# The 64-tap filter of a gated delta-rule block: banded products on TensorE instead of lag pieces and VectorE taps, and the 32-block merge issued in turn

### What is the reference?

```python
q = shortconv(hidden @ q_proj_w.T, q_conv_w)     # k and v likewise: 4-tap causal convolution, SiLU
...
# per head, in chunks of 32 tokens; kb = k * beta, v = v * beta
A = jnp.where(tri, 0.0, -jnp.einsum('bhncd,bhned->bhnce', kb, k))
for i in range(1, chunk):
    upd = jnp.einsum('...k,...kj->...j', A[..., i, :], A[..., :, :i])
    A = A.at[..., i, :i].add(upd)
inv = A + jnp.eye(chunk)
u = inv @ v
w = inv @ kb
def step(S, xs):
    attn = jnp.where(strict, 0.0, qi @ jnp.swapaxes(ki, -1, -2))
    u_adj = ui - wi @ S
    out_i = qi @ S + attn @ u_adj
    S = S + jnp.swapaxes(ki, -1, -2) @ u_adj
    return (S, out_i)
...
# v_direct = v; two causal filters per channel (fir_short_w: 5 taps, fir_long_w: 64 taps) run over it.
# Statistics of the four branches (short, long, delta, v) feed a small gate network, whose softmax
# weighs the branches; then a norm per head, o_proj, layer norm, residual, and a second gated block.
```

### Which lines change?

The filter becomes 256 products of a band of weights with windows of v: for one channel, a 96x32 band matrix (built on the host from the 64 taps, 3.1 MB, loaded by one DMA) times the 96-token windows of 16 blocks of 32 tokens. The windows are gathered from the token-major v by 12 DMAs, and the channel's 16 columns are read from them with a stride of 256 elements. Four channels go at a time, on four column tiles. The result lies with tokens on partitions; ScalarE copies it, and 64 further products with columns of the identity bring it back to channels on partitions, from where ScalarE copies it to its place. All pieces and taps leave the merge and the scan. The token-major copy of v and the query squares move ahead, and the GpSimd scaling of the token-major v waits for the window DMAs. The merge of the 32-token blocks issues its three positions in turn (one product of each, for 16 blocks, then for the other 16), and one wait of each half covers all three.

```diff
-SHIFTS = P // CH
-LAGS = KL // SHIFTS
-REPW = 528
+QUADS = P // CH
+TB = CH
+NB = WIN // TB
+WB = TB + KL
+CHANNELS = 64
+WINDOWS = WB // TB * QUADS
...
-FIR_PE = 11
-FIR_PIECES = HALVES * FIR_PE
-FILL = (4, 1, 1, 0, 1, 2, 2, 0, 2, 1, 0, 2, 0)
 CLOCK = (0, 0, 0, 1, 3, 1, 5)
-FIR_SCAN = (1, 1, 2, 0, 1, 3, 3, 3)
-FIR_AFTER = (1, 6)
-TAPS_EARLY, TAPS_MERGE, TAPS_SCAN = 7, 2, 4
...
-        rep = ca.take(2 * SHIFTS, REPW)
+        vwin = ca.take(NB, D)
...
+            sp.dma_start(band[0:WB, :], fir_band).then_inc(s["band_loaded"], 16)
+
+
+            sp.wait_ge(s["vtok_raw"], NPAIR)
+            for a in range(WB // TB):
+                for q in range(QUADS):
+                    n0 = (q + 2 - a) % QUADS
+                    t0 = (QUADS * TW - 2 + a + n0) // QUADS
+                    sp.dma_start(vwin[TB * a:TB * (a + 1), n0::QUADS, :], vtok[TB * q:TB * (q + 1), t0:t0 + TW, :]
+                                 ).then_inc(s["win_loaded"], 16)
...
-            pool.wait_ge(s["loaded_a"], 16 * NA)
-            pool.wait_ge(s["loaded_const"], 64)
-            pool.tensor_tensor(wdiag.rearrange("p g j m -> p (g j) m"), eye32.unsqueeze(1).to_broadcast([P, P, CH]),
-                               firdiag_s[:, :].unsqueeze(2).to_broadcast([P, P, CH]), ALU.mult).then_inc(s["wdiag_ready"], 1)
...
             pool.wait_ge(s["kn_ready"], 1)
+            pool.wait_ge(s["win_loaded"], 16 * WINDOWS)
...
+            pe.wait_ge(s["v_ready"], HALVES)
+            for n in range(NPAIR):
+                pe.wait_ge(s["ktok_ready"], NPAIR)
+                if n >= 2:
+                    pe.wait_ge(s["vtok_raw"], n - 1)
+                by_token(2 + n % 2, n, vT, "vtok_psum")
...
-            def filter_pieces(count):
-
-                for f in range(fir_done[0], min(fir_done[0] + count, FIR_PIECES)):
-                    hf, j = f // FIR_PE, f % FIR_PE
-                    if j == 0:
-                        pe.wait_ge(s[f"rep_loaded{hf}"], 16 * SHIFTS * SHIFTS)
-                        pe.wait_ge(s["wdiag_ready"], 1)
-                        pe.wait_ge(s["qprod_ready"], KC * HALVES)
-                    if hf == 1 and j == 0:
-                        pe.wait_ge(s["hp_ready"], 4)
-                        pe.wait_ge(s["qss_ready"], 2)
-                    for q in range(SHIFTS):
-                        g = hf * SHIFTS + q
-                        mm = pe.matmul(bank(7 - hf)[CH * q:CH * (q + 1), :], wdiag[:, g, j, :],
-                                       rep[:, g, LAGS - 1 - j:LAGS - 1 - j + WIN], start=(j == 0), stop=(j == FIR_PE - 1))
-                    if j == FIR_PE - 1:
-                        mm.then_inc(s["fir_psum"], 1)
-                    fir_done[0] = f + 1
...
-            def blocks(base, rows_in, rows_out, lhs, rhs, done):
-                for th in range(NTH):
-                    mm = pe.matmul(psum[rows_out, 512 * base + th * CH:512 * base + (th + 1) * CH], lhs(th, rows_in), rhs(th, rows_in),
-                                   start=True, stop=True)
-                    if th % (NTH // 2) == NTH // 2 - 1:
-                        mm.then_inc(s[done], 1)
+            def thirds(products, done, ready):
+
+                for half_ in range(2):
+                    if ready:
+                        pe.wait_ge(s[ready + ("_lo", "_hi")[half_]], 3)
+                    for th in range(NTH // 2 * half_, NTH // 2 * (half_ + 1)):
+                        for base, rows_in, rows_out, lhs, rhs in products:
+                            mm = pe.matmul(psum[rows_out, 512 * base + th * CH:512 * base + (th + 1) * CH], lhs(th, rows_in),
+                                           rhs(th, rows_in), start=True, stop=True)
+                    mm.then_inc(s[done], 1)
+
+            def filter_bands():
+
+                pe.wait_ge(s["band_loaded"], 16)
+                pe.wait_ge(s["win_loaded"], 16 * WINDOWS)
+                pe.wait_ge(s["hp_ready"], 4)
+                pe.wait_ge(s["qss_ready"], 2)
+                for c in range(CHANNELS):
+                    for g in range(QUADS):
+                        mm = pe.matmul(bank(6, 2)[CH * g:CH * (g + 1), NB * c:NB * (c + 1)], bands[0:WB, CHANNELS * g + c, :],
+                                       vwin[0:WB, :, CHANNELS * g + c], start=True, stop=True)
+                    if c % (CHANNELS // 2) == CHANNELS // 2 - 1:
+                        mm.then_inc(s["fir_psum"], 1)
+
+            def unmix_bands():
+
+                pe.wait_ge(s["ybt_ready"], 2)
+                for hf in range(HALVES):
+                    for n in range(NB):
+                        for e in range(2):
+                            g = 2 * hf + e
+                            mm = pe.matmul(bank(6 + hf)[DH * e:DH * e + DH, n * TB:(n + 1) * TB], ybt[:, :, n],
+                                           ident[:, CH * g:CH * (g + 1)], start=True, stop=True)
+                    mm.then_inc(s["unmix_psum"], 1)
 
             q0, q1, q2, q3 = (slice(CH * g, CH * (g + 1)) for g in range(4))
-            filter_pieces(FILL[12])
+            query_squares()
+            filter_bands()
+            unmix_bands()
             pe.wait_ge(s["g_ready"], 2 * NPAIR)
             pe.wait_ge(s["vtok_raw"], NPAIR)
             pe.wait_ge(s["xc_ready"], 1)
-            blocks(4, q3, q2, lambda th, r: gram[r, th, 2 * CH:3 * CH], lambda th, r: xc[r, th, :], "p32_psum")
-            filter_pieces(FILL[3])
             pe.wait_ge(s["mc_ready"], 1)
-            blocks(2, q0, q1, lambda th, r: gram[r, th, CH:2 * CH], lambda th, r: mc[r, th, :], "p32_psum")
-            filter_pieces(FILL[4])
-            blocks(0, q1, q0, lambda th, r: gram[r, th, 0:CH], lambda th, r: xc[r, th, :], "p32_psum")
-            filter_pieces(FILL[5])
-            query_squares()
-            pe.wait_ge(s["p32c"], 2)
-            blocks(4, q2, q2, lambda th, r: mc[r, th, :], lambda th, r: pc[r, th, :], "x32_psum")
-            filter_pieces(FILL[6])
-            pe.wait_ge(s["p32b"], 2)
-            blocks(2, q1, q1, lambda th, r: xc[r, th, :], lambda th, r: pc[r, th, :], "x32_psum")
-            filter_pieces(FILL[7])
-
-
+            thirds(((4, q3, q2, lambda th, r: gram[r, th, 2 * CH:3 * CH], lambda th, r: xc[r, th, :]),
+                    (2, q0, q1, lambda th, r: gram[r, th, CH:2 * CH], lambda th, r: mc[r, th, :]),
+                    (0, q1, q0, lambda th, r: gram[r, th, 0:CH], lambda th, r: xc[r, th, :])), "p32_psum", None)
+            thirds(((4, q2, q2, lambda th, r: mc[r, th, :], lambda th, r: pc[r, th, :]),
+                    (2, q1, q1, lambda th, r: xc[r, th, :], lambda th, r: pc[r, th, :]),
+                    (0, q0, q0, lambda th, r: mc[r, th, :], lambda th, r: pc[r, th, :])), "x32_psum", "p32")
...
-                filter_pieces(FIR_SCAN[t])
...
+            for w in range(2):
+                act.wait_ge(s["fir_psum"], w + 1)
+                act.activation(ybt[:, w * CHANNELS // 2:(w + 1) * CHANNELS // 2, :].rearrange("p c n -> p (c n)"), bank(6 + w), ACT.Copy
+                               ).then_inc(s["ybt_ready"], 1)
+            for hf in range(HALVES):
+                act.wait_ge(s["unmix_psum"], hf + 1)
+                act.activation(long_[:, hf, 1:], bank(6 + hf), ACT.Copy).then_inc(s["long_ready"], 1)
...
+            act.wait_ge(s["p32_psum"], 2)
+            for b, q in ((4, q2), (2, q1), (0, q0)):
+                act.activation(pc[q, hi], second(b, q), ACT.Copy).then_inc(s["p32_hi"], 1)
+            act.activation(m64[q0, :, 0:CH], mc[q0], ACT.Copy).then_inc(s["mdiag"], 1)
...
-            taps = [(LAGS * n + j, hf) for n in range(SHIFTS) for j in range(FIR_PE, LAGS) for hf in range(HALVES)]
-            taps_done = [0]
-
-            def filter_taps(count):
-                for i in range(taps_done[0], min(taps_done[0] + count, len(taps))):
-                    lag, hf = taps[i]
-                    src, tap, dst = vT[:, hf, WIN - lag:L - lag], firnat_s[:, hf, KL - 1 - lag:KL - lag], long_[:, hf, 1:]
-                    if i < HALVES:
-                        dve.wait_ge(s["v_ready"], HALVES)
-                        dve.tensor_scalar(dst, src, tap, None, ALU.mult).then_inc(s["fir_step"], 1)
-                    else:
-                        dve.wait_ge(s["fir_step"], i - 1)
-                        dve.scalar_tensor_tensor(dst, src, tap, dst, ALU.mult, ALU.add).then_inc(s["fir_step"], 1)
-                    taps_done[0] = i + 1
...
-            filter_taps(TAPS_EARLY)
-            for i, (b, q, done) in enumerate(((4, q2, "p32c"), (2, q1, "p32b"), (0, q0, "p32a"))):
-                dve.wait_ge(s["p32_psum"], 2 * i + 1)
-                dve.tensor_copy(pc[q, lo], first(b, q)).then_inc(s[done], 1)
-                filter_taps(TAPS_MERGE)
+            dve.wait_ge(s["p32_psum"], 1)
+            for b, q in ((4, q2), (2, q1), (0, q0)):
+                dve.tensor_copy(pc[q, lo], first(b, q)).then_inc(s["p32_lo"], 1)
...
-            def long_sum(hf):
-
-                dve.wait_ge(s["fir_psum"], hf + 1)
```

(110 more changed lines are left out.)

### Where does the old version spend its time?

One profiled execution on the slowest core, in us unless ns is written; L12 is line 12 of the kernel. 1 busy time (PEld: TensorE's weight loads), 2 busy tenths in 40 slices (PEclk: granted clock), 3 DMA queues, 4 the chain that ended last, 5 costly groups with the idle time before them and its releaser, 6 DMA issues.

```text
span 253.5 us, 4682 instructions; the slowest of 8 cores (250.5 to 253.5 us)
## 1 busy us (share of the span) xinstructions
PE 208.8 (82%) x1909; PEld 135.8 (54%) x1909; DVE 173.4 (68%) x386; ACT 86.8 (34%) x158; POOL 90.6 (36%) x75
## 2 busy tenths in 40 slices
PE   2889869899449999999359999889996976887990
PEld 1254445485147595767255966565463645553870
DVE  2538989999999502899988366363245792699474
ACT  2246743966311002000301021425697821000320
POOL 3368097499200009999800000000000067244011
PEclk9999965999955555755555999999999996897998
DMA  3992000343200000000000000000000000000001
GB/s 101 242 177 87 4 3 3 74 108 91 72 1 3 3 0 1 3 3 0 0 3 0 0 3 0 3 0 3 0 3 0 1 3 0 0 0 3 0 20 62
DMA packets 7654, 6.82 MB, mean 27 GB/s; under 512 B 2513, under 2 KB 6482, under 8 KB 7634
## 3 DMA queue, kind: packets, MB, share of 16 engines
q1 hardware_dynamic: 7634, 6.53, 10.2%
HBM read 3.84 MB, written 0.52 MB: 17 GB/s over the span
## 4 chain that ended last, share of the span: by engine, by line
PE 53%; DVE 35%; issue 4%; DMA 3%; ACT 2%; POOL 1%; SPq 0%; POOLq 0%; DVEq 0%
DVE long L1375 8%; PE psum L612 7%; DVE regB L1331 6%; PE psum L670 6%; PE psum L518 5%; DVE regB L1336 5%; DMA xt<-x 3%; PE psum L856 3%; PE psum L733 3%; PE psum L833 3%; PE psum L501 2%; PE psum L739 2%; PE psum L775 2%; PE psum L898 1%; PE psum L713 1%
## 5 line engine op out<-in xcount | busy, mean ns | idle before, releaser
L1375 DVE SCALAR_TENSOR_TENSOR long<-vT,firnat_s,long 128x512 f32<-128x512 f32 x38 | 42.6, 1177 | 0.1
L477 POOL TENSOR_TENSOR ktok<-ktok,short 128x512 f32<-128x512 f32 x2 | 2.2, 1092 | 78.9 <-ACT ktok L1188 78.9
L612 PE MATMUL psum<-regA,regF 128*32 128x512 f32 x176 | 30.3, 808 | 0.0
L518 PE MATMUL psum<-hT,wkvq_s 128*128 128x512 f32 (+1 forms) x48 | 21.4, 602 | 0.5 <-ACT regB L1036 0.5
L1331 DVE TENSOR_TENSOR regB<-regB 128x60 f32<-128x60 f32 (+36 forms) x52 | 17.0, 361 | 0.3
L670 PE MATMUL psum<-regB,regC 32*32 32x32 f32 x192 | 10.4, 236 | 7.1 <-DVE regB L1344 7.1
L518 PEld LDWEIGHTS psum<-hT,wkvq_s 128*128 128x128 f32 x48 | 9.9, 231 | 11.3 <-issue 9.9
L670 PEld LDWEIGHTS psum<-regB,regC 32*32 32x32 f32 x192 | 10.2, 151 | 9.7 <-issue 9.7
L1261 DVE SCALAR_TENSOR_TENSOR regA<-psum,conv_s,regA 128x512 f32<-128x512 f32 (+3 forms) x18 | 12.0, 744 | 4.6 <-ACT regA L1015 4.6
L1336 DVE TENSOR_TENSOR regB<-regB 128x60 f32<-128x60 f32 (+36 forms) x52 | 13.4, 292 | 0.3
L387 POOL TENSOR_TENSOR rq<-rq,tiny 128x16 f32<-128x16 f32 (+1 forms) x2 | 0.4, 205 | 29.7 <-ACT rq L1092 29.7
(11 more groups left out here) (263 smaller groups left out, 486.2 us busy)
## 6 DMA issues: line engine op xcount, KB each, us to landing
regA<-vT SPq DMA_DIRECT2D x32, 65.9 KB, 2.0
xt<-x SPq DMA_DIRECT2D x2, 512.0 KB, 5.9
wkvq_s<-wkvq SPq DMA_DIRECT2D x3, 256.0 KB, 6.7
out<-regA SPq DMA_DIRECT2D x4, 128.0 KB, 1.8
w1h_s<-w1h SPq DMA_DIRECT2D x1, 256.0 KB, 4.6
w1s_s<-w1s SPq DMA_DIRECT2D x1, 256.0 KB, 5.2
wo_s<-wo SPq DMA_DIRECT2D x1, 256.0 KB, 5.6
wr_s<-w_r SPq DMA_DIRECT2D x1, 256.0 KB, 6.2
```

What stands on the lines that cost most here:

```text
L518: mm = pe.matmul(dst, wkvq_s[:, n, c, hf * P:(hf + 1) * P], hT[:, c, lo:lo + width], start=(c == 0), stop=(c == 1))
L612: mm = pe.matmul(bank(7 - hf)[CH * q:CH * (q + 1), :], wdiag[:, g, j, :], rep[:, g, LAGS - 1 - j:LAGS - 1 - j + WIN], start=(j == 0), stop ...
L1375: dve.scalar_tensor_tensor(dst, src, tap, dst, ALU.mult, ALU.add).then_inc(s["fir_step"], 1)
```

### How fast was the old version?

| what | value |
|---|---|
| time, median of 3 | 256.08 us (255.41 to 257.77) |
| span of the profiled execution (slowest core) | 253.5 us |
| TensorE busy | 208.8 us (82%) |
| VectorE busy | 173.4 us (68%) |
| ScalarE / GpSimd busy | 86.8 us / 90.6 us |
| filter pieces on TensorE (L612), x176 | 30.3 us busy |
| filter taps on VectorE (L1375), x38 | 42.6 us busy, mean 1177 ns |
| 32-block merge on TensorE (L670), two groups of x192 | 10.4 us and 9.4 us busy |
| chain that ended last | PE 53%, DVE 35%; taps L1375 8%, pieces L612 7%, merge L670 6% |

### Did it help?

Faster: a run takes 2.5% less time than it did.

| what | before | after |
|---|---|---|
| time, median of 21 runs each | 255.65 us (254.69 to 257.77) | 253.43 us (247.49 to 259.90) |
| ratio after / before | | 0.9749, 95% interval 0.9702 to 0.9797 |
| span of the profiled execution (slowest core) | 253.5 us | 251.5 us |
| spans of the eight cores in it | 250.5 to 253.5 us | 238.3 to 251.5 us |
| VectorE busy | 173.4 us | 140.9 us |

The kernel became a little faster, by far less than forecast, and its time now scatters over 12 us.

A forecast was written before the change was run, and what follows sets the result against it. The prediction took TensorE and VectorE to set the end in turn where the change acts. Later merge start +14, shorter merge -34 and scan -2 sum to -22, so 234 us, 222 to 250 in 8 of 10 cases.

The forecast's parts named there:

- the merge starting 14 us later: Ahead of the merge: filter, way back and copies now come first, so the merge starts near 87 us, +14.
- a merge shorter by 34 us: From merge start to scan: 32 us instead of 66.5, with three tiles in turn and no taps or pieces, -34.
- on balance: In the scan: up to 14 us of pieces saved, but TensorE may lose its clock of 0.99; -2 in all.
- 14 filter pieces of 1 us: In the scan before the change: 14 pieces of about 1.0 us each stand between its steps.
- at 67 us: Filter start: query squares at 61.3 us before, some 5 us later behind the earlier value copies, so about 67 us.
- the forecast of 8 to 16: Filter ahead of the merge: 512 small instructions at 16 ns, twice that at the low clock, 8 to 16 us.
- the forecast of 4 to 7: Way back after the filter: 128 instructions that bring tokens back take 4 to 7 us.
- The strongest way to a slower time: Filter and scan: tiles that do not overlap plus a low-clock scan give 262 us; slower by over 1%: 0.06.
- Strided columns that keep the filter's tiles from overlapping: In the filter: 512 instructions at 53 ns, 27 us instead of 12, so +15.
- a scan at the low clock that costs 13 us more than forecast: In the scan: TensorE at the low clock costs about 13 us more.

### Why was the prediction wrong?

The forecast was 234 us (222 to 250): the merge starting 14 us later, a merge shorter by 34 us, and a scan that changes by -2 us "on balance". Measured were 253.43 us. The direction was right, the size was not. On the slowest core of each profile the merge started 7.9 us later than forecast, was 4.7 us shorter than forecast, and the scan came out 17.1 us longer than forecast; so one step, the scan, made most of the difference.

**The main cause: the scan lost TensorE's clock.** The wide filter pieces (four column tiles of 512 columns) that the change took out were what TensorE had done before its clock rose to 2.4 GHz ahead of the scan. The kernel before ran its early scan at a granted clock of 0.99 to 1.00 on all eight cores; after the change all eight entered it at 0.50, and the clock came back at scattered moments, at 134 us on the fastest core and after 164 us on the slowest. From the first product of the scan to the hidden layer of the gate the profiled slowest core took 59.4 us instead of 44.3: +15.1 us where the forecast said -2. At the full clock the same scan takes 39.6 us, as the first of the three runs named next shows, so the lost clock cost that core some 20 us. The step that failed is this balance: the loss of the clock was named, but set nearly even with the pieces that the scan was to lose. Three runs show the cause. Four unneeded 128x128 products of 512 columns ahead of the scan, 5 us of extra work, brought the changed kernel to 245.41 us, with the clock at 0.98 to 1.00 on all cores from 136 to 150 us. About 7 us of narrow 64x64 products of 64 columns at the same place left the clock at 0.50 and the time at 260.60 us. And the kernel before with 10 of its 22 pieces left out took 266.42 us instead of 254.94, with the clock at 0.50 as the scan began. The Trainium skill, page "TensorE: Matmul & The Clock Gate", Part 1, "What's actually happening", says that the throttled level is the default and that activity releases it; the windows agree for the wide products, with 0.50 ahead of them and 0.98 to 1.00 behind them, but not for the narrow ones, with which TensorE was busy for 14.00 of 14.00 us at 0.50.

Two things stay open. What brings the clock back when nothing wide stands ahead of the scan is not shown: with the load of the band weights held back, it had returned by 136 to 150 us on all cores of the profiled run. And on another chip the kernel before, with all its pieces, took 270.35 us, with some cores at a mean clock of 0.74 to 0.77.

**The slowest core sets the time.** The forecast weighed the loss of the clock as one number for all cores. But the clock came back at a different moment on each core: spans of 238.3 to 251.5 us in one run, where the kernel before had 250.5 to 253.5. The metric takes the largest of eight. The fastest core's 238.3 us is near the forecast, the slowest is not.

**A count was wrong.** The forecast put 14 filter pieces of 1 us into the scan. The chain before shows 8 instructions for a piece, and six pieces in the scan, 5.8 us; the rest of the 22 had been done before it. So the scan had less to win than the forecast set against the lost clock. With the four wide products ahead of it the scan took 39.6 us on six of eight cores, 44.3 less 4.7; on the other two, where the clock fell again, it took 43.1 us.

**The merge started 22 us later, not 14.** The forecast let the filter start when ScalarE had made the query squares, at 67 us. They were made at 67.7 us, but the filter started at 72.27: it also had to wait for TensorE to sum the squares (3.57 us at the low clock) and for ScalarE to copy the sums, which the forecast left out. In the kernel before, these sums and the small products issued with them stood inside the merge (5.2 us of its chain), so some 4 to 5 us of the later start, and of the shorter merge, are work that only moved. And the squares were made as late as that in part because TensorE paused 6.65 us at 30 us, in the middle of the Gram products (keys times keys), against 2.56 us before. With the 3.1 MB load of the band weights held back until those products were done, the pause was 1.9 to 2.3 us on all cores and the filter started 4.4 us earlier; so that load had lengthened the pause. The filter then took 14.7 us. That this lies within the forecast of 8 to 16 is partly luck: its instructions went at 16 ns even at the low clock, half of what the forecast took there, and four pauses that it did not have added 6.0 us. The way back took 7.5 us, a little over the forecast of 4 to 7.

**The merge was better than forecast.** Estimated were 32 us, measured 27.8 instead of 66.5. Two things were right here: the taps and pieces left the chain (VectorE's share of it fell from 35% to 13%), and three tiles in turn overlap. With the positions one after the other the stretch of the 32-block products took 19.3 us instead of 10.3, and the two runs 258.72 and 269.21 us.

**The strongest way to a slower time** had two parts in the forecast. Strided columns that keep the filter's tiles from overlapping did not happen: 16 ns per instruction. The other, a scan at the low clock that costs 13 us more than forecast, happened and went further: 17.1 us more on the slowest core. It had been given too little weight.

Added up for the slowest core: +21.9 (later merge), -38.7 (shorter merge), +15.1 (scan), -0.2 (rest) = -1.9 us of span; 253.5 became 251.5.

### What carries over to other kernels?

Work that looks movable on TensorE can hold its clock, as the wide pieces did here: before taking it out, look at the granted clock of the stages behind it, and price these also with rows taken at the low clock (here 3.31 us in place of 1.73 for the same 16 instructions of the scan). Where the metric is the slowest of several cores, price such a loss at its worst core, not at its mean. Small products whose tiles differ are worth issuing in turn: here 10.3 us instead of 19.3.

### What did the runs show of the hardware that was not expected?

- TensorE busy is not TensorE at full clock: with narrow products added ahead of the scan it was busy for 14.00 of 14.00 us at a granted clock of 0.50, on all eight cores.
- Dense small products met pauses: 1.3 to 1.7 us after groups of 120 to 128 matmul instructions and as many weight loads, 6.0 us in the filter, and 1.23 us once in the merge. The Trainium skill, page "Runtime: NRT & Kernel Launch", "Instruction fetch mechanics", says that instructions are refilled in blocks of 256 and that the cost is mostly hidden. The spacing agrees (128 + 128 instructions); if the pauses are this refill, which was not tested, it was not hidden here, at 16 ns per matmul instruction.
- A 3.1 MB load that no engine was waiting for yet lengthened a pause of TensorE to 3.9 to 8.0 us; with the load held back it was 1.9 to 2.3 us.
